# A gate's last small product with its weights and its activations swapped, in a decoder layer's mixing stage

## What was changed

The four tiles of the 128 x 20 matrix, padded by zeros to 32 columns, become the weights, and the GELU tiles the moving operand: four products of 256 columns, each in a column group of 32 of its own, which leave four parts of the logits, transposed, on 4 x 32 partitions of one PSUM bank (logit_parts). ScalarE copies the bank to SBUF (copy_parts). A second product per sequence (logits), with the copied parts as weights and a selection matrix of 128 x 20 as moving operand, adds the four parts, turns them to tokens on partitions and divides by the temperature, for the selection holds the inverse temperature instead of ones. Its output goes to the bank SUMS, one of the two of the scores. The bias is multiplied by the inverse temperature once, ahead of the loop, and VectorE's multiplication in each turn goes. In TensorE's turn logit_parts stands where logits stood, after the last solve_rows; logits comes after hidden_x(0).

```diff
+            pool.memset(M.gw2[:, :, :], 0.0).then_inc(gw2_blank, 1)
...
-        DELTA, STATT, LOGITS = EVEN, CROSS, CROSS + 1
+        DELTA, STATT, LOGITS, SUMS = EVEN, CROSS, CROSS + 1, ODD
...
             def scores(j, u):
+                if not is_early(j, u, 2):
+                    pe.wait_ge(logits_step, 2 * i - 3)
...
             def cross_blocks(j, u):
-                    pe.wait_ge(shifted, i - 1)
...
+            def logit_parts(j, u):
+                i = 2 * j + u
+                pe.wait_ge(gelu_done, 2 * (i + 1))
+                for m in range(GH // 128):
+                    mm = pe.matmul(psum[QUART * m:QUART * m + QUART, LOGITS, 0:P * L], M.gw2[:, m, :], hid[:, m, :],
+                                   start=True, stop=True)
+                mm.then_inc(parts_mm, 1)
+
             def logits(j, u):
                 i = 2 * j + u
-                pe.wait_ge(gelu_done, 2 * (i + 1))
-                for t in range(P):
-                    for m in range(GH // 128):
-                        mm = pe.matmul(psum[:, LOGITS, t * H * NP:t * H * NP + H * NP], hid[:, m, t * L:t * L + L],
-                                       M.gw2[:, m, :], start=(m == 0), stop=(m == GH // 128 - 1))
+                pe.wait_ge(parts_kept, i + 1)
+                if is_first(j) and u == 0:
+                    pe.wait_ge(sel_made, 3)
+                pe.wait_ge(masked, i + 1 if isinstance(j, int) and i == PAIRS - 1 else i + 2)
+                pe.wait_ge(shifted, i)
+                for t in range(P):
+                    mm = pe.matmul(psum[:, SUMS, t * H * NP:(t + 1) * H * NP], part[:, t * L:t * L + L], sel[:, :, :].rearrange("p h f -> p (h f)"),
+                                   start=True, stop=True)
                 mm.then_inc(logits_mm, 1)
...
-                             (hidden_stats(1), 2), (solve_rows(3), 1), (logits, 2), (hidden_x(0), 1), (delta_rows, 1),
+                             (hidden_stats(1), 2), (solve_rows(3), 1), (logit_parts, 2), (hidden_x(0), 1), (logits, 2), (delta_rows, 1),
...
+            def copy_parts(j, u):
+                i = 2 * j + u
+                act.wait_ge(parts_mm, i + 1)
+
+                act.wait_ge(logits_mm, i)
+                act.activation(part[:, :], psum[:, LOGITS, 0:P * L], ACT.Copy).then_inc(parts_kept, 1)
...
-                             (keep_rows(3), 0), (normalize, 3), (square_mix, 2), (exps, 1), (square_paths, 0))
+                             (keep_rows(3), 0), (copy_parts, 1), (normalize, 3), (square_mix, 2), (exps, 1), (square_paths, 0))
...
                 dve.tensor_tensor(lg[:, :, :, :].rearrange("p b h f -> p b (h f)"),
-                                  psum[:, LOGITS, 0:P * H * NP].rearrange("p (b n) -> p b n", b=P),
-                                  wide(M.gb2[:, :], [128, P, H * NP], 1), ALU.add).then_inc(logits_step, 1)
-                dve.wait_ge(logits_step, 3 * i + 1)
-                dve.tensor_tensor(lg[:, :, :, :], lg[:, :, :, :],
-                                  wide(wide(M.inv_tau[:, :], [128, H, NP], 2), [128, P, H, NP], 1),
-                                  ALU.mult).then_inc(logits_step, 1)
-                dve.wait_ge(logits_step, 3 * i + 2)
+                                  psum[:, SUMS, 0:P * H * NP].rearrange("p (b n) -> p b n", b=P),
+                                  wide(bias[:, :], [128, P, H * NP], 1), ALU.add).then_inc(logits_step, 1)
+                dve.wait_ge(logits_step, 2 * i + 1)
...
+            temper = wide(M.inv_tau[:, :], [128, H, NP], 2)
+            dve.tensor_reduce(sel[:, :, :].rearrange("p h f -> p (h f)"),
+                              M.ident[:, :].rearrange("p (m c) -> p c m", m=GH // 128)[:, 0:H * NP, :], AX.X, ALU.add).then_inc(sel_made, 1)
+            dve.tensor_tensor(bias[:, :].rearrange("p (h f) -> p h f", h=H), M.gb2[:, :].rearrange("p (h f) -> p h f", h=H), temper,
+                              ALU.mult).then_inc(sel_made, 1)
+            dve.wait_ge(sel_made, 2)
+            dve.tensor_tensor(sel[:, :, :], sel[:, :, :], temper, ALU.mult).then_inc(sel_made, 1)
```

More of the change, by code:

```diff
@@ L275, in project_and_filter @@
         cleared = sem("constants_cleared")
+        gw2_blank = sem("gw2_blank")
         ident_set = sem("ident_set")
@@ L724, in _ @@
             act.dma_start(M.wo[:, :, :], M.wo_dram.rearrange("(k p) n -> p k n", p=128)).then_inc(constants_in, 16)
-            act.dma_start(M.gw2[:, :, :], M.gw2_dram.rearrange("(k p) n -> p k n", p=128)).then_inc(constants_in, 16)
+            act.wait_ge(gw2_blank, 1)
+            act.dma_start(M.gw2[:, :, 0:H * NP], M.gw2_dram.rearrange("(k p) n -> p k n", p=128)).then_inc(constants_in, 16)
             for n in range(NFC):
@@ L1005, in mix_paths @@
         hid = sb("gate_hiddenT", [128, GH // 128, P * L])
+        sel = sb("logit_selection", [128, H, NP])
+        bias = sb("logit_bias", [128, H * NP])
+        part = sb("logit_partsT", [128, P * L])
         lg = sb("gate_logits", [128, P, H, NP])
@@ L1049, in mix_paths @@
         gelu_done = signal("gelu_done")
+        sel_made = signal("logit_selection_made")
+        parts_mm = signal("logit_parts_mm")
+        parts_kept = signal("logit_parts_kept")
         logits_mm = signal("logits_mm")
@@ L1342, in step @@
                     act.wait_ge(hidden_mm, 2 * i + g + 1)
-                    act.wait_ge(logits_mm, i)
+                    act.wait_ge(parts_mm, i)
                     for m in (2 * g, 2 * g + 1):
@@ L1441, in shift_logits @@
                 dve.tensor_tensor(lg[:, :, :, :].rearrange("p b h f -> p b (h f)"),
-                                  psum[:, LOGITS, 0:P * H * NP].rearrange("p (b n) -> p b n", b=P),
-                                  wide(M.gb2[:, :], [128, P, H * NP], 1), ALU.add).then_inc(logits_step, 1)
-                dve.wait_ge(logits_step, 3 * i + 1)
-                dve.tensor_tensor(lg[:, :, :, :], lg[:, :, :, :],
-                                  wide(wide(M.inv_tau[:, :], [128, H, NP], 2), [128, P, H, NP], 1),
-                                  ALU.mult).then_inc(logits_step, 1)
-                dve.wait_ge(logits_step, 3 * i + 2)
+                                  psum[:, SUMS, 0:P * H * NP].rearrange("p (b n) -> p b n", b=P),
+                                  wide(bias[:, :], [128, P, H * NP], 1), ALU.add).then_inc(logits_step, 1)
+                dve.wait_ge(logits_step, 2 * i + 1)
                 dve.tensor_reduce(hsum[:, 0, :, :], lg[:, :, :, :], AX.X, ALU.max).then_inc(logits_step, 1)
-                dve.wait_ge(logits_step, 3 * i + 3)
+                dve.wait_ge(logits_step, 2 * i + 2)
                 dve.tensor_tensor(lg[:, :, :, :], lg[:, :, :, :], wide(hsum[:, 0, :, :], [128, P, H, NP], 3),
@@ L2773, in program @@
             M.gw1s = mix("gw1s", [80, GH])
-            M.gw2 = mix("gw2", [128, GH // 128, H * NP])
+            M.gw2 = mix("gw2", [128, GH // 128, QUART])
             M.filtered = mix("filtered", [128, len(FIRS), NFC, B, FC])
```

## The program it belongs to

```python
gate_in = jnp.concatenate([hs, stats_flat], -1)
logits = jax.nn.gelu(gate_in @ gW1 + gb1, approximate=False) @ gW2 + gb2
logits = logits.reshape(b, Ln, H, P)
tau = jax.nn.softplus(log_tau) + 0.5
probs = jax.nn.softmax(logits / tau[:, None], -1)
eps = jax.nn.sigmoid(eps_logit) * 0.2
probs = probs * (1.0 - jnp.sum(eps, -1, keepdims=True)) + eps
o = jnp.einsum('blhp,blhpd->blhd', probs, paths)
```

## The kernel as it stood

| | us |
|---|---|
| median of 3 runs | 1453.32 |
| lowest and highest run | 1452.68, 1458.87 |
| the profiled execution's own time | 1457.75 |
| its span, first to last instruction | 1456.0 |
| TensorE busy | 1285.7 (88%) |
| VectorE busy | 926.4 (64%) |
| ScalarE busy | 637.2 (44%) |
| GpSimd busy | 529.2 (36%) |
| first to last product of the logits (line 1252) | from 321.4 to 608.6 |

### Profiler output for the unedited kernel

The page is one execution under the profiler, slowest core; times in us unless marked ns, Lnnn a source line. Parts: engine busy times, 40 slices in busy tenths (PEclk is TensorE's granted clock), DMA queues, the critical chain, the costliest instruction groups (busy, mean ns, idle before and its releaser), DMA issues. The chain is left out here.

```text
span 1456.0 us, 24868 instructions
## 1 busy us (share of the span) xinstructions
PE 1285.7 (88%) x8361; PEld 974.0 (67%) x8361; DVE 926.4 (64%) x1725; ACT 637.2 (44%) x1208; POOL 529.2 (36%) x462
## 2 busy tenths in 40 slices
PE   7889556789999999759999999979989999999895
PEld 2434356678888888638777887754667777777553
DVE  7899778569999999636666566656622222222396
ACT  4444249857777777613343333322023233233223
POOL 4556500015555554513223322211334444444211
PEclk9999878889999999869999999989999999999998
DMA  5898685743333333212232222123021111111354
GB/s 115 224 230 243 161 243 165 237 113 102 102 87 87 86 101 94 88 37 77 77 106 92 70 64 66 62 88 119 0 69 62 64 62 63 62 62 66 108 169 135
DMA packets 147260, 155.04 MB, mean 106 GB/s; under 512 B 63424, under 2 KB 112160, under 8 KB 145632
## 3 DMA queue, kind: packets, MB, share of 16 engines
q1 hardware_dynamic: 132704, 120.16, 28.0%
q0 software_dynamic: 8224, 29.11, 7.8%
q10 hardware_dynamic: 6240, 4.53, 1.0%
HBM read 101.44 MB, written 42.86 MB: 99 GB/s over the span
## 5 line engine op out<-in xcount | busy, mean ns | idle before, releaser
L2684 DVE TENSOR_TENSOR hidden<-unit_psum,gate 128x352 f32<-128x352 f32 x71 | 37.2, 524 | 202.1 <-ACT gate L2647 202.1
L2065 POOL TENSOR_TENSOR scores<-scores,score_max 128x1024 f32<-128x1024 f32 x32 | 60.7, 1898 | 194.3 <-DVE score_max L1994 194.3
L523 PE MATMUL proj_psum<-filtered 128*128 128x512 f32 x192 | 96.4, 650 | 24.4 <-DMA filtered<-in_xT 15.0
L1919 ACT ACTIVATE scoresT<-mix_attend_psum 128x512 f32<-128x512 f32 x64 | 38.0, 597 | 178.4 <-PE mix_attend_psum L1813 178.4
L2461 POOL DMA_INDIRECT arena<-x_rows,token_of_slot x71 | 69.0, 972 | 120.1 <-PE unit_psum L2573 103.1
L598 PE MATMUL proj_psum<-window,arena 128*128 128x128 f32 x512 | 74.6, 312 | 39.5 <-issue 19.8
L2598 PE MATMUL unit_psum<-wd,hiddenT 128*128 (+1 forms) x426 | 104.0, 380 | 0.7 <-ACT hiddenT L2655 0.7
L780 DVE SCALAR_TENSOR_TENSOR filtered<-proj_psum,conv_taps,filtered 128x508 f32<-128x508 f32 (+1 forms) x144 | 95.0, 733 | 14.1 <-ACT filtered L645 14.1
L733 ACT ACTIVATE filtered<-proj_psum 32x512 f32<-32x512 f32 x144 | 84.6, 587 | 36.0 <-PE proj_psum L598 32.6
L598 PEld LDWEIGHTS proj_psum<-window,arena 128*128 128x128 f32 x512 | 72.0, 224 | 42.1 <-issue 26.8
L2579 PE MATMUL unit_psum<-wg,rowsT 128*128 x284 | 96.4, 462 | 0.7 <-ACT rowsT L2641 0.7
(11 more groups left out here) (285 smaller groups left out, 3104.9 us busy)
## 6 DMA issues: line engine op xcount, KB each, us to landing
neg_decay_blocks<-in_gw1s POOLq DMA_DIRECT2D x8, 1280.0 KB, 10.5
arena<-in_fir SPq DMA_DIRECT2D x32, 288.0 KB, 3.6
ndg<-filtered SPq DMA_DIRECT2D x8, 1024.0 KB, 5.8
arena<-ndg SPq DMA_DIRECT2D x16, 512.0 KB, 3.9
arena<-in_ctxT SPq DMA_DIRECT2D x16, 512.0 KB, 3.9
arena<-outs SPq DMA_DIRECT2D x32, 256.0 KB, 2.8
window<-value SPq DMA_DIRECT2D x32, 192.0 KB, 3.4
filtered<-in_xT SPq DMA_DIRECT2D x8, 512.0 KB, 5.5
```

Source lines behind the costliest of these rows:

```text
L523: mm = pe.matmul(psum[:, pair_bank(n, p, m % 2), :], wqkv[m // KD][:, k, (m % KD) * 128:(m % KD) * 128 + 128], xT[:, u, k, :], start=(k == ...
L2065: pool.tensor_tensor(sc[:, i % 2, t, :, :], sc[:, i % 2, t, :, :], wide(mx[:, t, :], [128, XH, L], 2), ALU.subtract).then_inc(shifted[t], 1)
```

## Expected

The prediction took TensorE to set the mixing loop's pace before the change and VectorE after it. Steady turns' 9 us plus 1.5 for filling and draining, less under 1, gave 9.5 us net: 1444 us, likely between 1438.5 and 1450.

## Measured

The kernel now needs 0.87% less time.

The changed kernel took 1443.57 us (median of 6 runs, 1441.3 to 1447.06) against 1454.7 us for the kernel before (median of 6, 1452.13 to 1458.87). The ratio is 0.9913 with a 95% interval of 0.9896 to 0.9931, that is 12.7 us less, between 10.0 and 15.1; the two medians themselves lie 11.1 us apart.

What follows compares the result with a forecast made beforehand.

Steps and rivals of the forecast that it cites:

- Before the change TensorE sets the turn, and VectorE is half a microsecond behind: Mixing loop, turn of about 19.5 us: TensorE sets the pace by half a microsecond, VectorE is next.
- VectorE idles nowhere else: Mixing loop: VectorE idles only where the residual waits for the output product, 0.53 us a turn.
- TensorE saves about 0.9 us a turn: Logits on TensorE: 1.96 us become 0.5 for four column-group products and 0.5 for the selection's two.
- ScalarE's copy between: Between the two sets of logits products: the copy, estimated at 0.4 us, hides behind hidden_x(0), 1.11 us.
- VectorE then bounds the loop, so of the 0.9 us only some 0.75 counts: Mixing loop after the change: VectorE, freed only of 0.53 and 0.23 us, limits the gain to some 0.75 a turn.
- VectorE's multiplication adds to it: VectorE's turn: dropping one multiplication, 0.2 us and a gap, frees 0.23 us besides the 0.53 us wait.
- Twelve steady turns give 9 us, filling and draining 1.5, and VectorE instructions ahead of the loop take back under 1: Whole mixing loop: 9 us from some twelve steady turns, perhaps 1.5 more, three small instructions costing under 1; net 9.5.
- The way to the other side, 1464 us if the column groups did not overlap: Logits on TensorE: without overlap 2.7 us instead of 1.96, 0.7 more in 16 turns; slower by over 0.5%: chance 0.05.

## Afterwards

### Why the prediction was right on the time and missed a step

**The main cause.** TensorE set the turn of the mixing loop before the change, and the swap took 0.77 us from TensorE in one stretch of each turn: from the logits' start to cross_blocks it was 4.48 us and is 3.71. The turn fell by 0.78 us, from 19.57 to 18.79, and the stage from 343.2 to 332.1 us. With VectorE's multiplication put back into the changed kernel the stage took 332.3 us, so nearly all of the gain is TensorE's. The forecast was 1444 us; the median is 1443.57 (ratio 0.9913, 0.9896 to 0.9931). That the two lie 0.4 us apart is partly luck: the forecast took 9.5 us off 1453.32, and the medians of the six runs each differ by 11.1, from 1454.7.

**Before the change TensorE sets the turn, and VectorE is half a microsecond behind: held.** With VectorE's multiplication taken out of the kernel before, and nothing else changed, the turn stayed at 19.56 us and the time at a ratio of 0.9989 (0.9974 to 1.0005). VectorE's wait for the output product grew from 0.53 to 0.78 us. TensorE's work and its waits for the copy of mixedT fill the eight turns of the kernel before (150.71 and 5.8 of 156.52 us). That VectorE idles nowhere else was a loose reading: it idled 1.04 us a turn, and the half that is not the wait lies in gaps of under 0.1 us between its instructions, which the changed kernel keeps (0.50 us a turn).

**TensorE saves about 0.9 us a turn: somewhat high, it saved 0.77.** The four products in column groups, put at 0.5 us from the similar products of cross attention, take 0.57; the two products with the selection matrix, put at 0.5, take 0.37. hidden_x(0) between them grew by 0.02. But the old logits were taken at 1.96 us, the length of their row, while the next product started 1.81 us after them. And delta_rows, which now follows products of 20 columns instead of 256, takes 1.81 us start to start instead of 1.73; why was not tested. That makes 0.77. ScalarE's copy between, put at 0.4 us, takes 0.38 and is hidden in the steady turns, as forecast.

**VectorE then bounds the loop, so of the 0.9 us only some 0.75 counts: this step failed.** TensorE still sets the turn. With the row maximum and its subtraction left out of the changed kernel, 6.15 us less VectorE busy time in eight turns, the turn stayed at 18.79 us. With one of TensorE's products left out of the changed kernel, which spared it 0.42 us, it fell to 18.69 and no further. VectorE's limit is therefore 18.69 us, 0.88 below the old turn and not 0.76: adding up its listed wait of 0.53 and the freed 0.23 undercounts what it can give, since the wait also took away the 0.08 us by which the residual otherwise overlaps the reduction ahead of it. (That makes 0.84; where the last 0.04 lies is open.) All that TensorE saved counted. The step came near the right figure because the two limits lie a tenth of a microsecond apart.

**VectorE's multiplication adds to it: hardly.** With the multiplication put back into the changed kernel the steady turn was 18.94 us, so it is worth 0.16 us there. Little of that is left at the end, as one interval behind the steady turns is 0.6 us shorter: the stage took 332.3 us against 332.1. Taken out of the kernel before by itself it was worth nothing (343.0 us against 343.2).

**Twelve steady turns give 9 us, filling and draining 1.5, and VectorE instructions ahead of the loop take back under 1: the terms held, somewhat low in sum.** Of the 15 intervals between the pairs' logits, the twelve from the second to the thirteenth gave 9.4 us, and the first and the last two 1.9. The way to the first logits grew by 0.3 us, with the three instructions in it (0.51 us of VectorE up to the start of the next) and the first copy, which is not hidden there, and the way out of the stage shrank by 0.1. That makes 11.1 us, where 9.5 were forecast.

**The way to the other side, 1464 us if the column groups did not overlap: did not happen.** The 128 records of these products, 391 ns each, took 10.2 us together.

**Here the busy shares do not name the engine that sets the turn.** In the changed kernel VectorE is busy 97.3% of eight turns (146.31 of 150.30) and TensorE 96.1% (144.48), and still, of the two cuts, only the one in TensorE's work shortened the turn. The Trainium skill, "Perfetto Trace Analysis", section Identifying the Most-Contended Engine, calls the engine of highest occupancy the most contended and the one to optimize first; TensorE's headroom it judges by the arithmetic done or by the busy share of the weight loads, here 78% (117.78 of 150.30). By either share of TensorE that would be VectorE, and the run with less work for it shows no gain in the turn, so the measurement decides against it.

### What to carry to other kernels

Where two engines are nearly full, take a little work from each in turn and read the length of a turn, not the busy shares: the one whose cut shortens the turn sets it. Here that took differences of 0.1 us which no total time would have shown. A small product that reloads a full set of weights for 20 columns can be turned round, so that its small matrix is the weights in column groups of 32 and the long side streams; the price is a copy and a second small product, which must find cover in the engine's order. Take an engine's cost from start to start, check over the whole stage what a steady turn promises (the 0.16 us a turn of VectorE's multiplication came to 0.2 us in all), and expect an unlisted wait where an instruction loses its usual overlap with the one ahead of it.

### What the runs showed of the hardware

One VectorE instruction, the product of the mixed paths with their inverse norms (128 x 512), did not keep its time though its work was the same: 1.06 us on average of eight turns in the changed kernel and 0.68 in the changed kernel without the row maximum and its subtraction. In the first, VectorE and GpSimd began together:

```profile
507.18 0.61 POOL L1590 TENSOR_TENSOR delta_path<-delta_path,gate_exps 128x256 f32<-128x256 f32 x1
...
507.25 1.09 DVE L1520 TENSOR_TENSOR mixed<-mixed,mixed_inverse_norms 128x512 f32<-128x512 f32 x1
```

and in the second VectorE began half a microsecond behind GpSimd's start:

```profile
505.70 0.61 POOL L1584 TENSOR_TENSOR delta_path<-delta_path,gate_exps 128x256 f32<-128x256 f32 x1
...
506.18 0.68 DVE L1514 TENSOR_TENSOR mixed<-mixed,mixed_inverse_norms 128x512 f32<-128x512 f32 x1
```

That the two engines hold each other up there is an inference from these rows; no run took GpSimd's work away. Of the 0.77 us a turn of VectorE's busy time that went with the row maximum, 0.39 are the two instructions left out and 0.38 this one product.
